# A masked matmul, two layer norms and a gated low-rank product on eight cores: who centres the first rows, when mask pieces are fetched, and repeated products on TensorE

## The edit

GpSimd's share of the centring starts at tile 7 in place of tile 4; tiles 4 to 6 are centred by ScalarE alone, 4096 columns instead of 2048. Mask pieces 8 and 9 are issued at GpSimd's step 4 instead of 8, and pieces 10 to 15 at its steps 8, 10 and 12; VectorE sums 8 to 15 after the statistics of tiles 8, 10, 12 and 14 instead of 10 to 13. After the product of job 0 with each of tiles 0 to 5, TensorE does 16 products of 128x512 into the bank that comes next; nothing reads them.

```diff
+WARM_TO = 5
+WARM = 16
+
-SHARED = 4
+SHARED = 7
...
                 if t >= SHARED:
                     normalised(t)
-                if t == 8:
+                if t == 4:
                     mask_of(8, 2)
-                if 10 <= t <= 12:
-                    mask_of(2 * t - 10, 2)
+                if t in (8, 10, 12):
+                    mask_of(t + 2, 2)
...
+            def warm(n):
+
+                wait_bank(pe, n)
+                for k in range(WARM):
+                    pe.matmul(bank(n)[:], lhsT(0, k), slot(0)[:, 0:512],
+                              start=True, stop=True)
...
                     u += len(tiles)
+                    if job is JA[0] and tiles[0] <= WARM_TO:
+                        warm(u)
...
             for t in range(7, NT):
                 token_stats(t)
-                if 10 <= t <= 13:
-                    mask_of(2 * t - 12, 2)
+                if t in (8, 10, 12, 14):
+                    mask_of(t, 2)
```

## The computation

```python
x = x + _layernorm(attn(_layernorm(x)))     # attn: data @ (weight * block_mask).T
x = x + _layernorm(ffn(_layernorm(x)))      # x: (1, 16384, 4096) f32

# attn: mask is int32 (4096, 4096), in 32x32 blocks
block_mask = mask.reshape(nb, 32, kb, 32).sum(axis=(1, 3)) > 0
# ffn: 28 experts, top 2, rank 8
base = xf @ base_W.T
logits = xf @ gate_W.T                      # top-2 softmax -> gate_full
h = einsum('nd,erd->ner', xf, lora_A) * (gate_full * 2)[:, :, None]
out = base + einsum('ner,eor->no', h, lora_B)
```

## The kernel as it stood

| | us |
|---|---|
| median of 3 runs | 2098.61 (2096.84 to 2124.45) |
| the profiled execution, device time | 2098.56 |
| its span in the profile, slowest core | 2097.0 (cores 2088.3 to 2097.0) |
| TensorE busy (matmul) | 1967.6 (94%) |
| VectorE, ScalarE, GpSimd busy | 769.6, 531.4, 137.3 |
| mean granted clock of TensorE, by core | 0.974 to 0.980 |

### Profiler output for the unedited kernel

The page is one execution under the profiler, slowest core; times in us unless marked ns, Lnnn a source line. Parts: engine busy times, 40 slices in busy tenths (PEclk is TensorE's granted clock), DMA queues, the critical chain, the costliest instruction groups (busy, mean ns, idle before and its releaser), DMA issues.

```text
span 2097.0 us, 27699 instructions; the slowest of 8 cores (2088.3 to 2097.0 us)
## 1 busy us (share of the span) xinstructions
PE 1967.6 (94%) x10528; PEld 1001.6 (48%) x10528; DVE 769.6 (37%) x1613; ACT 531.4 (25%) x1257; POOL 137.3 (7%) x150
## 2 busy tenths in 40 slices
PE   1578999999999999999999999999999999999896
PEld 1467744444444444444474445444446444444342
DVE  4667442404034316387458663000005132101055
ACT  2555411111111121123221223321111111111144
POOL 1154200000000000000000000000000000000000
PEclk7789999999999999999999999999999999999998
DMA  9988886819189946788959995555414898749786
GB/s 207 276 243 181 146 151 113 146 37 145 40 143 153 157 103 231 153 203 240 230 113 232 244 264 128 106 101 100 94 32 129 219 245 236 168 88 208 168 278 219
DMA packets 81523, 349.64 MB, mean 167 GB/s; under 512 B 8944, under 2 KB 41712, under 8 KB 61040
## 3 DMA queue, kind: packets, MB, share of 16 engines
q0 software_dynamic: 19296, 150.68, 44.0%
q1 hardware_dynamic: 25488, 165.72, 23.8%
q10 hardware_dynamic: 36608, 31.47, 4.7%
HBM read 416.71 MB, written 81.79 MB: 238 GB/s over the span
## 4 chain that ended last, share of the span: by engine, by line
PE 78%; DMA 12%; DVE 6%; issue 2%; POOL 1%; ACT 1%; DVEq 0%; ACTq 0%; POOLq 0%; SPq 0%
PE ps L708 71%; DMA ring<-xp 3%; PE ps L686 3%; PE ps L720 3%; DMA reg<-mk 3%; DMA ring<-wtw 2%; DMA ring<-bw 2%; DVE bst L908 2%; PE ps L673 1%; DMA misc<-wtw 1%; DVE ring L900 1%; POOL xT L491 1%; DMA xT<-mk 1%; DVE msum L878 1%; DVE xT L972 1%
## 5 line engine op out<-in xcount | busy, mean ns | idle before, releaser
L708 PE MATMUL ps<-ring,xT 128*128 128x512 bf16 (+1 forms) x7808 | 1615.0, 367 | 17.5 <-DMA ring<-bw 12.6
L708 PEld LDWEIGHTS ps<-ring,xT 128*128 128x128 bf16 x7808 | 767.0, 98 | 834.0 <-issue 26.8
L815 ACT ACTIVATE evs<-ps 128x512 bf16<-128x512 f32 (+1 forms) x256 | 145.9, 570 | 1258.4 <-PE ps L708 620.9
L878 DVE TENSOR_REDUCE msum<-reg 128x2 f32<-128x2048 bf16 x56 | 127.7, 2284 | 123.6 <-DMA reg<-mk 123.6
L708 PE MATMUL ps<-misc,xT 128*128 128x512 bf16 x768 | 167.7, 379 | 2.4 <-DVE misc L900 2.4
L900 DVE TENSOR_SCALAR ring<-ring,bm 128x512 bf16<-128x512 bf16 (+1 forms) x280 | 81.5, 371 | 218.2 <-DMA ring<-wtw 218.1
L817 ACT ACTIVATE ps<-ps 128x512 f32<-128x512 f32 (+1 forms) x272 | 153.5, 564 | 0.0
L785 ACT ACTIVATE xT<-ps 128x1024 bf16<-128x1024 bf16 x128 | 120.5, 1033 | 18.7 <-PE ps L673 16.5
L1010 DVE COPY sst<-ps 128x28 f32<-128x28 f32 x16 | 2.9, 184 | 326.9 <-PE ps L686 326.9
L708 PEld LDWEIGHTS ps<-misc,xT 128*128 128x128 bf16 x768 | 75.2, 98 | 92.9 <-issue 2.9
L1080 DVE TENSOR_SCALAR misc<-xT,sst 128x2048 f32<-128x2048 bf16 x16 | 20.6, 1284 | 267.9 <-DMA y<-misc 267.6
(11 more groups left out here) (88 smaller groups left out, 721.7 us busy)
## 6 DMA issues: line engine op xcount, KB each, us to landing
ring<-bw POOLq DMA_DIRECT2D x29, 2048.0 KB, 16.9
ring<-wtw POOLq DMA_DIRECT2D x16, 2048.0 KB, 19.4
misc<-x SPq DMA_DIRECT2D x64, 512.0 KB, 11.4
reg<-mk POOLq DMA_DIRECT2D x56, 512.0 KB, 7.1
y<-misc SPq DMA_DIRECT2D x24, 1024.0 KB, 11.0
stga<-evs ACTq DMA_DIRECT2D x128, 128.0 KB, 6.8
xT<-stga SPq DMA_DIRECT2D x16, 1024.0 KB, 10.4
x1s<-xT SPq DMA_DIRECT2D x16, 1024.0 KB, 15.0
```

The source lines that it names most:

```text
L708: ins = pe.matmul(b[:, 0:nw], lhsT(t, k), w[:, (k - k0) * nw:(k - k0 + 1) * nw], start=(k == 0), stop=(k == KC - 1 and not low))
L815: sc.activation(out, p, AF.Copy, accum_out=acol[:, col:col + 1])
L878: v.tensor_reduce(msum[:, 2 * q:2 * q + 2], mpiece(q).rearrange("p (b z) -> p b z", b=2, z=1024), AX.X, ALU.add).then_inc(c_mr, 1)
```

## Forecast, written ahead of the run

In the first 255 us the last-ending chain was taken to run through transfers of x, VectorE's statistics and mask pieces, not TensorE; -2 - 1.5 = about -3.5 us from 2098.6 gives 2095 us, range 2086 to 2101 us.

## On the chip

Change in run time: -0.51%.

| | before | after |
|---|---|---|
| median, us | 2097.73 | 2088.22 |
| ratio | | 0.9949, 95% interval 0.9936 to 0.9961 |
| profiled execution, us | 2098.56 | 2086.62 |
| cores, spans in the profile | 2088.3 to 2097.0 | 2075.5 to 2085.1 |

A forecast was written before the change was run, and what follows sets the result against it.

The forecast's parts named there:

- waits near 220 us: TensorE's idle gaps of 0.8, 0.7 and 0.4 us near 220 us; later tiles' earlier statistics remove them, -2 us.
- a higher clock: First 255 us: a shorter cold stretch gives perhaps 1.5 us; the product at 170.3 us took 5.2 us, others 3.7.
- the 7 us stall near 168 us: TensorE's 7.1 us loss at 168.9 us, ScalarE standing in front of tile 11's centring; expected to stay in the main.
- they lie in idle time or are taken in by later waits: Repeated products, 3.5 us a tile: idle time after tiles 0, 2, 4; waits absorb the delay after 1, 3, 5.
- under 2 us, off the last chain: Tiles 4 to 6: ScalarE's full rows (3.7 us) replace GpSimd's halves (5.4 us); under 2 us, not on the last chain.
- later statistics about 6 us sooner: Pieces 8 and 9 fetched early give later tiles their statistics about 6 us sooner, removing the 2 us near 220.
- The branch that came true: Alternative case around tile 11: pieces 10 and 11 come early, the 7 us stall goes, 2087 us; no chance given.
- after 222 us TensorE only multiplies: From 222 us to the end TensorE only multiplies, so what it gains before then reaches the end.

## Afterwards

### Why the prediction was right in direction and range, and short in size

**What it said.** The forecast was 2095 us, -3.5 us, with 2086 to 2101 us as the range; measured were 2088.2 us, a ratio of 0.9949. The direction and the range held; the gain is about three times the one forecast. Forecast were -2 us from waits near 220 us and -1.5 us from a higher clock, with the 7 us stall near 168 us staying.

**The main cause of the gain.** In the kernel before, TensorE stood 7.2 us (mean of the cores) between 145 and 180 us, because mask pieces that VectorE sums ahead of tile 11's statistics came late; ScalarE waited for these statistics in front of its evictions, and the PSUM banks stayed full. With the change that idle time is 2.1 us. The pieces come sooner mainly because the load of x for tile 11 is issued 0.7 to 2.3 us behind them and no longer 0.1 us. The proof is a kernel without any repeated product in which only that load was held until the first of the two pieces had landed: its stall is 0.0 us on all cores and its ratio 0.9946, where the same kernel without the hold had 4.6 us and 0.9981. So of 5.1 thousandths the delay of that load is worth about 3; the other 2 come from the new order of the pieces and GpSimd's later start together, which bring the stall from 7.2 to 4.6 us with the load still 0.1 us behind. Put by time: of the 8.8 us won at the start of the full-width products, 5.1 are the stall and 1.9 the waits near 220 us.

**The step that failed.** The prediction reasoned that pieces 10 and 11 take the place of 8 and 9, issued at the same time beside the same loads of x, and wrote "I expect them to come as late, and the 7 us stall to stay in the main". The issue time was right (131 to 133 us). "Beside the same loads" was wrong by about 1 to 2 us, and that decides. On two cores, with a distance of 0.9 and 1.0 us, the stall stayed as forecast (5.9 and 6.6 us), and one of them is the slowest of the profiled execution; on the other six it fell to 0 to 1.9 us. The forecast missed by some 7 us because it put this term, about 5 us in the mean of the cores, at nothing, and because it had no term for the 4.9 us that are won after the full-width products have started.

**The repeated products.** Forecast: they lie in idle time or are taken in by later waits, and cost nothing. This held: the block of products that starts near 143 us before starts near 144 us after, and with the repeats alone the kernel took 0.9993 of the time before. What was not seen is that work which is off the last chain can still set when transfers start. The group after tile 4 stands ahead of tile 7's transposes; it puts off ScalarE's copy of tile 7, so its centring of tile 8, so the release of the buffer and the load of tile 11. With that one group of 16 kept out of six the ratio was 0.9960, so the other 80 products added nothing that the intervals can tell. Keeping TensorE busy for the sake of its clock does not carry the gain: with the repeats alone the clock from 120 to 160 us was 1.00 in place of 0.83 to 0.91 and nothing was won, and the kernel with the held load had a mean clock of 0.977 to 0.982, near the 0.974 to 0.980 of before, and the full gain.

**The clock.** Forecast: a shorter cold stretch gives perhaps 1.5 us. On a core that stalls, the products behind the stall still run slowly, with the repeats in place: 32 of them took 5.83 us against 3.66 us on a core without a stall. The forecast took its 1.5 us from just that block (5.2 us where others take 3.7) while it kept the stall, which is inconsistent: those 1.5 us, and up to 2.2, come with the stall's end and not by themselves.

**GpSimd's share.** Forecast: under 2 us, off the last chain. Mis-sized. Moved alone it brings forward by 8 us the block of 160 products that stands ahead of the stall; 5.2 of them are there because GpSimd's centring of tile 6 had held up VectorE's masking of weights (8.44 us with, 3.26 us without). About half is lost again: the pieces still stand ahead of tile 11, the stall grows to 8.8 us, the full-width products start 4.6 us sooner, and the ratio is 0.9988. In the whole change the block starts where it did before, so there these 8 us are taken up, most of them by the almost 5 us that the early pieces cost.

**The order of the pieces.** Forecast: later statistics about 6 us sooner, which removes 2 us of waits near 220 us. Right: the idle time after 180 us went from 1.9 to 0.0 us. Alone the new order is worth nothing (1.0007, there with pieces 8 and 9 issued one step earlier): it delays the block of 160 products by almost 5 us.

**Parts and whole.** The three parts alone give 0.9993, 1.0007 and 0.9988, which multiply to 0.9988; the whole gives 0.9949. The gain lies in how they meet: GpSimd's later start makes room early, the pieces move work out of the later stretch, and the repeated products delay one transfer behind another.

**The branch that came true.** The prediction had one: "if pieces 10 and 11 come early and the stall goes, 2087 us". That is what happened on six cores. It had no cause and no chance of its own. A look at the issue times of two queues in the kernel before, 131.03 us for the pieces and 131.16 us for the load, would have suggested one.

**From 222 us to the end.** Forecast: after 222 us TensorE only multiplies, so what is gained before reaches the end. It waits later too (3.9 us near 930 us, 13.2 us for `bw` items, means of the kernel before), and these waits changed with the rest: 8.8 us were won at 250 us and 13.7 us at the last product. That the gain was not eaten up there is a piece of luck: the prediction had no reason for it.

**What stays open.** With the load of x issued 0.9 to 1.1 us behind the pieces the stall stayed on four cores (of the changed kernel, and of the one with a single group of repeats), and with 0.7 and 0.8 us it was gone on two others. The packets say where the difference lies: on the first four the load of x moved 0.28 to 0.33 MB in the 3 us that begin 3 us after the issue of the pieces, on the other two 0.10 and 0.20 MB. Why its packets came later there was not tried. Nor was the wait for a masked item near 930 us, which with the 2 us that follow it still differs between cores (1.2 to 5.3 us in the changed kernel).

### What to carry to other kernels

Where a small transfer on the critical chain and a large one that has slack are issued within a microsecond or two of each other, look at the issue times and the packets of both queues; here holding the large one back was worth more than each of the three parts alone. A change that adds work to an engine's idle time is judged also by what the engines behind it release, and when. When a change of several parts beats their sum, find the one event that they move together, and move it directly: here one wait in front of one load did the work of 96 products, and took the stall away on all cores.

### What the runs showed of the hardware

- Two transfers in flight share the DMA engines, and who is first counts for much. The pieces (512 KB each as written) landed 6.6 to 9.2 us after their issue with the next load of x (2048 KB) held back, and were summed only 14 to 18 us after it, VectorE waiting for them, where that load went out 0.1 us behind them.
- The share goes by packets and not by bytes. In the kernel before (core 5, 137 to 143 us) the pieces' queue had 81 packets and 0.33 MB, the queue of x 72 packets and 1.08 MB: about 4 KB a packet against about 15 KB. That each DMA engine takes turns between the queues that have work for it, packet by packet, is what the Trainium skill says in "DMA: Bandwidth & Descriptors", section "Queues, rings and completion order"; the trace agrees, with 81 packets against 72.
- A group of eight `tensor_scalar` instructions of VectorE on bf16, 3.26 us by themselves, took 8.44 us beside one `tensor_scalar` of GpSimd of 5.58 us. The Trainium skill states this in "SBUF — State Buffer", section "Who interferes with whom": the two engines share a pair of ports under an exclusive lock, and the second to ask blocks fully. The trace agrees: the difference, 5.2 us, is nearly GpSimd's whole instruction.
- A stall of 5.5 us was followed by the lower clock level: granted 0.50 from 168 to 172 us and 0.72 from 172 to 176 us on core 4 of the changed kernel, with 32 products in 5.83 us, against 1.00 and 3.66 us on core 6, which had no stall. In the kernel before, 64 products behind a wait of 4.5 us near 940 us took 16.8 us, against 14.0 us behind a wait of 1.2 us in the changed one (core 5 of both).
